# Node stage of layer two, both small layers and the offsets in seven steps of one block; offsets spread over partitions by a repeating DMA

### Which function is being tuned?

```python
h = elu(spline_conv(ones, row, col, basis, idx, stn1_w, stn1_b))     # layer one, 64 features
h = elu(spline_conv(h, row, col, basis, idx, stn2_w, stn2_b))        # layer two: sum / degree + bias, elu
h = elu(h @ stn3_w + stn3_b)                                         # small layer, 64 x 64
t = h @ stn4_w + stn4_b                                              # small layer, 64 x 3
new_pseudo = clip(pseudo + t[col] - t[row], 0.0, 1.0)
basis2, idx2 = spline_basis(new_pseudo)
x = layernorm(x + spline_conv(x, row, col, basis2, idx2, conv_w, conv_b))
```

### What was edited?

The node stage, the small layers and the offsets become part of `last_conv`'s block. They run in seven groups of up to four tiles, in a staggered order over eleven turns: each turn takes one group through each of several operations. The bias of layer two is now added by ScalarE after the transpose, on features, and elu is the larger of y and exp(min(y, 0)) - 1. The offsets are stored to `t_nodes` by group; four DMAs then read `t_nodes` and write `t_row`, each repeating its rows on 32 partitions. The clearing of tiles moves to GpSimd, and the constants of VectorE into the turns. The tile `extra` of layer two is used for layer three too.

```diff
-            finish(nc, sb, sem, (*node_sems, 2), blocks, extra, inv_degree, bt2, FH, hid, "two")
-        with ExitStack() as c3:
-            t_row = sb("t_row", [P, BASE + 2 * TPB, D], F32, c3)
-            t_sb = sb("t_sb", [P, NT, D], F32, c3)
-            x_nodes = sb("x_nodes", [P, NT, FIN], F32, c3)
-            extra = sb("extra3", [P, NT, FIN], F32, c3)
-            apart = sb("apart3", [P, 4, 1024 // (NQ * FIN), NQ, FIN], F32, c3)
-            apart_o = sb("apart_o3", [P, OT, NM // 2, FIN], F32, c3)
-            t_node(nc, sb, ps, sem, hid, wt3, bt3, wt4, bt4, ident, t_sb, t_nodes, x, x_nodes, apart, apart_o)
-            last_conv(nc, sb, ps, sem, held, rec, ovn_i, t_sb, t_nodes, t_blocks, t_row, of_tile, ident, iota,
-                      npid, one, rounds, blocks, extra, hid, ov_lo, ov_hi, wc, x_slots, x, x_nodes, apart, apart_o)
-            finish(nc, sb, sem, (*node_sems, 3), blocks, extra, inv_degree, btc, FIN, None, "three", x_nodes, out)
+            with ExitStack() as c3:
+                t_row = sb("t_row", [P, BASE + 2 * TPB, D], F32, c3)
+                t_sb = sb("t_sb", [P, NT, D], F32, c3)
+                x_nodes = sb("x_nodes", [P, NT, FIN], F32, c3)
+                apart = sb("apart3", [P, 4, 1024 // (NQ * FIN), NQ, FIN], F32, c3)
+                apart_o = sb("apart_o3", [P, OT, NM // 2, FIN], F32, c3)
+                last_conv(nc, sb, ps, sem, held, rec, ovn_i, t_sb, t_nodes, t_row, of_tile, ident, iota, npid, one, rounds,
+                          blocks, extra, hid, inv_degree, bt2, wt3, bt3, wt4, bt4, ov_lo, ov_hi, wc, x_slots, x, x_nodes, apart, apart_o)
+                finish(nc, sb, sem, (*node_sems, 2), blocks, extra[:, :, 0:FIN], inv_degree, btc, x_nodes, out)
...
-        t_quad = agg[0:NQ].rearrange("p f u n -> p (f u n)")[:, 0:BASE * D]
-        row_ps = agg_ps[:, :, :].rearrange("p u (h n) -> p (u h) n", h=2)
-        ROW_COLS = 480
-        ROW_STEPS = BASE * D // ROW_COLS
+        bank = agg_ps[:, :, :].rearrange("p u (h n) -> p (u h) n", h=2)
+        flat = agg[0:FH].rearrange("p f u n -> p (f u n)")
+        wide = NT * P
+        y_t, e_t = flat[:, 0:wide], flat[:, wide:2 * wide]
+        e3_t = basis[0:FH].rearrange("p r t k -> p (r t k)")[:, 0:wide]
+        bt4_knots = sb("bt4_knots", [P, D], F32, c)
...
-            sp.dma_start(t_blocks, t_sb[:, :, :].rearrange("p t d -> p (t d)")).then_inc(blocks_out, 16)
-            sp.wait_ge(blocks_out, 16)
...
+            for i, (a, b) in enumerate(GR):
+                sp.wait_ge(m_t, i + 1)
+                sp.dma_start(t_nodes[a * P:b * P, :].rearrange("(t p) d -> p t d", p=P), t_sb[:, a:b, :]).then_inc(m_stored, 16)
+            sp.wait_ge(m_stored, 16 * NG)
             for q in range(NQ):
-                sp.dma_start(t_quad[q:q + 1, :].rearrange("o (b j d) -> o b j d", b=NT, d=D),
-                             t_blocks[q * Q:(q + 1) * Q, :].rearrange("j (b d) -> b j d", d=D).unsqueeze(0)).then_inc(quad_in, 16)
+                sp.dma_start(t_row[q * Q:(q + 1) * Q, 0:BASE, :].rearrange("p (b j) d -> p b (j d)", j=Q),
+                             t_nodes.rearrange("(b q j) d -> q b (j d)", q=NQ, j=Q)[q:q + 1].to_broadcast([Q, NT, Q * D])).then_inc(t_row_in, 16)
...
+            nc.gpsimd.memset(x_nodes[:, :, :], 0.0).then_inc(x_clear, 1)
+            nc.gpsimd.memset(t_row[:, BASE:BASE + PAIR, :], 0.0).then_inc(x_clear, 1)
+            nc.gpsimd.memset(hot_o[:, :], 0.0).then_inc(x_clear, 1)
+            nc.gpsimd.memset(apart[:, :, :, :, :], 0.0).then_inc(x_clear, 1)
+            nc.gpsimd.memset(apart_o[:, :, :, :], 0.0).then_inc(x_clear, 1)
+            pool.wait_ge(m_stored, 16 * NG)
...
+            def total(i):
+                a, b = GR[i]
+                nch.did(nc.vector.tensor_tensor(hid[:, a:b, :], blocks[:, a:b, 0:FH], extra[:, a:b, :], ALU.add))
+            def mean(i):
+                a, b = GR[i]
+                dve.wait_ge(m_node, i + 1 if i < 2 else 2 * i)
+                nch.did(nc.vector.tensor_tensor(hid[:, a:b, :], hid[:, a:b, :], inv_degree[:, a:b].unsqueeze(2).to_broadcast([P, b - a, FH]), ALU.mult))
+            def low_part(i, of, to, ready, done):
+                ts = slice(GR[i][0] * P, GR[i][1] * P)
+                dve.wait_ge(ready, i + 1)
+                nc.vector.tensor_scalar(to[:, ts], of[:, ts], 0.0, None, ALU.min).then_inc(done, 1)
+            def elu(i, of, e, ready, done):
+                ts = slice(GR[i][0] * P, GR[i][1] * P)
+                dve.wait_ge(ready, i + 1)
+                nc.vector.scalar_tensor_tensor(out=of[:, ts], in0=e[:, ts], scalar=-1.0, in1=of[:, ts], op0=ALU.add, op1=ALU.max).then_inc(done, 1)
+            def shift(i):
+                a, b = GR[i]
+                dve.wait_ge(m_w4, i + 1)
+                nc.vector.scalar_tensor_tensor(out=t_sb[:, a:b, :], in0=got[:, i % 2 * 4, 0:(b - a) * D].rearrange("p (t d) -> p t d", d=D),
+                                               scalar=float(KS - 1), in1=bt4_knots[:, :].unsqueeze(1).to_broadcast([P, b - a, D]),
+                                               op0=ALU.mult, op1=ALU.add).then_inc(m_t, 1)
...
+            def clear():
+                dve.wait_ge(x_clear, 3)
+                dve.wait_ge(m_turned, NG)
+                dve.wait_ge(m_node, 2 * NG)
+                nc.vector.memset(extra[:, :, 0:F], 0.0)
+                nc.vector.memset(spread, 0.0).then_inc(o_spread, 1)
...
+            total(0)
+            total(1)
+            mean(0)
+            nc.vector.tensor_scalar(bt4_knots[:, :], bt4[:, :], float(KS - 1), None, ALU.mult)
+            for s in range(NG + 4):
+                if s + 2 < NG:
+                    total(s + 2)
+                if s + 1 < NG:
+                    mean(s + 1)
+                if s < NG:
+                    low_part(s, y_t, e_t, m_y, m_low)
+                if 0 <= s - 1 < NG:
+                    elu(s - 1, y_t, e_t, m_exp, m_hid)
+                if 0 <= s - 2 < NG:
+                    low_part(s - 2, e_t, e3_t, m_y3, m_low3)
+                if 0 <= s - 3 < NG:
+                    elu(s - 3, e_t, e3_t, m_exp3, m_act3)
+                if 0 <= s - 4:
+                    shift(s - 4)
+                if s == 3:
+                    expand_const()
+                if s == 5:
+                    ident_const()
+                if s == 8:
+                    clear()
+            assert cch.n == CONSTS, cch.n
...
+            dve.wait_ge(m_t, NG)
...
             for i in range(U):
-                if i == 2:
-                    constants(pch)
+                if i == 5:
                     row_nodes(0)
                 t = mask_group(0, i, i, t_col[:, i * G_TILES:(i + 1) * G_TILES, :] if i < G else t_far[:, (i - G) * G_TILES:(i - G + 1) * G_TILES, :])
             ch.need(t)
-            dve.wait_ge(t_row_copied, ROW_STEPS)
+            dve.wait_ge(t_row_in, 16 * NQ)
+            dve.wait_ge(x_clear, 5)
...
+            def with_bias(i, of, bias, to, ready, done):
+                a, b = GR[i]
+                hold(act, ready, i + 1, held["act"])
+                nc.scalar.activation(to[:, a * P:b * P], of[0:FH, 0:(b - a) * P], ACT.Identity, bias=bias[:, :]).then_inc(done, 1)
+            def power(i, e, ready, done):
+                ts = slice(GR[i][0] * P, GR[i][1] * P)
+                act.wait_ge(ready, i + 1)
+                nc.scalar.activation(e[:, ts], e[:, ts], ACT.Exp).then_inc(done, 1)
             take_low(0, PAIR)
+            for s in range(NG + 3):
+                if s < NG:
+                    with_bias(s, bank[:, s % 2], bt2, y_t, m_turned, m_y)
+                if 0 <= s - 1 < NG:
+                    power(s - 1, e_t, m_low, m_exp)
+                if 0 <= s - 2 < NG:
+                    with_bias(s - 2, bank[:, 2 + s % 2], bt3, e_t, m_w3, m_y3)
+                if 0 <= s - 3:
+                    power(s - 3, e3_t, m_low3, m_exp3)
             for i in range(U):
                 one_hot(i, i)
-                if i == 4:
-                    take_row(0)
             take_low(1, G * G_TILES)
             one_hot(U, 0)
-            t_row_flat = t_row[:, 0:BASE, :].rearrange("p t d -> p (t d)")
-            for i in range(ROW_STEPS):
-                act.wait_ge(t_row_ready, i + 1)
-                nc.scalar.copy(t_row_flat[:, i * ROW_COLS:(i + 1) * ROW_COLS], row_ps[:, i % 4, 0:ROW_COLS]).then_inc(t_row_copied, 1)
...
+            def turn_node(i):
+                a, b = GR[i]
+                hold(pe, m_node, min(2 * i + 3, 2 * NG), held["pe"])
+                if i >= 2:
+                    hold(pe, m_y, i - 1, held["pe"])
+                for n in range(a, b):
+                    last = nc.tensor.transpose(bank[0:FH, i % 2, (n - a) * P:(n - a + 1) * P], hid[:, n, :], ident[:, :])
+                last.then_inc(m_turned, 1)
+            def third(i):
+                a, b = GR[i]
+                hold(pe, m_hid, i + 1, held["pe"])
+                if i >= 2:
+                    hold(pe, m_y3, i - 1, held["pe"])
```

(190 more changed lines are left out.)

18 lines of the change are left out of this document (2 added, 16 removed).

### What does the profiler show before the change?

The page is one execution under the profiler, slowest core; times in us unless marked ns, Lnnn a source line. Parts: engine busy times, 40 slices in busy tenths (PEclk is TensorE's granted clock), DMA queues, the critical chain, the costliest instruction groups (busy, mean ns, idle before and its releaser), DMA issues. The chain is left out here.

```text
span 3110.0 us, 72229 instructions
## 1 busy us (share of the span) xinstructions
PE 2095.4 (67%) x24843; PEld 1732.0 (56%) x24843; DVE 1874.0 (60%) x5307; ACT 1182.0 (38%) x1888; POOL 2070.8 (67%) x2136
## 2 busy tenths in 40 slices
PE   5666555555553067388778877777787558988886
PEld 4665455545453044265666665565565347777775
DVE  8887676777674048354545445545444457777774
ACT  3444343333332045133223333322333236666563
POOL 1777777777777633477777777777777337777771
PEclk9955555555555569699999998899899769999998
DMA  2000000000000010221222222222222122222221
GB/s 100 3 3 3 3 3 3 3 3 3 3 3 3 15 39 0 59 55 49 56 55 55 49 55 49 54 55 55 49 56 55 28 20 30 31 25 30 29 30 18
DMA packets 217225, 95.96 MB, mean 31 GB/s; under 512 B 194306, under 2 KB 197736, under 8 KB 216804
## 3 DMA queue, kind: packets, MB, share of 16 engines
q0 software_dynamic: 63904, 47.85, 8.4%
q1 hardware_dynamic: 152892, 42.98, 6.1%
q10 hardware_dynamic: 260, 2.56, 0.2%
HBM read 68.62 MB, written 25.00 MB: 30 GB/s over the span
## 5 line engine op out<-in xcount | busy, mean ns | idle before, releaser
L278 POOL DMA_INDIRECT slots<-record,slot_i x784 | 760.0, 969 | 305.5 <-issue 246.3
L1608 POOL DMA_INDIRECT feattwo<-table,index x800 | 757.1, 946 | 257.8 <-issue 237.9
L1498 PE MATMUL agg_pstwo<-aparttwo,basistwo 128*125 128x256 f32 x1600 | 447.3, 442 | 219.4 <-DVE aparttwo L1327 121.8
L1498 PEld LDWEIGHTS agg_pstwo<-aparttwo,basistwo 128*125 128x125 f32 x1600 | 344.5, 222 | 318.4 <-issue 253.6
L1859 POOL DMA_INDIRECT t_far<-t_nodes,t_index x296 | 358.2, 1210 | 90.2 <-issue 90.2
L531 PE MATMUL lookup<-places,hot_t 128*128 128x75 f32 x1568 | 345.0, 408 | 107.5 <-ACT hot_t L596 107.5
L531 PEld LDWEIGHTS lookup<-places,hot_t 128*128 128x128 f32 x1568 | 327.0, 316 | 130.1 <-issue 130.1
L1327 DVE TENSOR_TENSOR aparttwo<-feattwo,factorstwo 128x1024 f32<-128x1024 f32 x200 | 243.1, 1216 | 259.4 <-DMA feattwo<-table,index 259.4
L1416 ACT COPY aggtwo<-agg_pstwo 125x1024 f32<-125x1024 f32 x200 | 202.4, 1012 | 488.7 <-PE agg_pstwo L1498 488.7
L1516 PE MATMUL rows_pstwo<-aggtwo,wttwo 125*64 125x64 f32 x9728 | 293.7, 222 | 51.9 <-ACT aggtwo L1422 18.6
L1516 PEld LDWEIGHTS rows_pstwo<-aggtwo,wttwo 125*64 125x64 f32 x9728 | 288.7, 138 | 69.1 <-issue 69.0
(11 more groups left out here) (333 smaller groups left out, 3639.1 us busy)
## 6 DMA issues: line engine op xcount, KB each, us to landing
feattwo<-table,index POOLq DMA_INDIRECT x800, 2.4
x_slots<-x_part SPq DMA_DIRECT2D x25, 512.0 KB
apart<-x_slots SPq DMA_DIRECT2D x400, 32.0 KB
slots<-record,slot_i POOLq DMA_INDIRECT x784, 2.1
slots<-zeros SPq DMA_DIRECT2D x1, 5544.0 KB, 21.6
t_far<-t_nodes,t_index POOLq DMA_INDIRECT x296
apart_o<-x_slots SPq DMA_DIRECT2D x208, 8.0 KB
rec<-slots SPq DMA_DIRECT2D x12, 224.0 KB, 2.5
```

The source lines that it names most:

```text
L278: pool.indirect_dma_start(slots, bass.IndirectOffsetOnAxis(ap=slot_i[:, u, j:j + 1], axis=0), record[:, u, j, :], None).then_inc(sent[u], 16)
L1498: last = nc.tensor.matmul(agg_ps[:K, at, j * NQ * F:(j + 1) * NQ * F], basis[:, i % 2, j, :], apart[:, i % 2, j].rearrange("p q f -> p (q ...
L1608: pool.indirect_dma_start(feat[:, h.feat, j, :], None, table, bass.IndirectOffsetOnAxis(ap=index[:, h.feat, j:j + 1], axis=0)).then_inc(ca ...
```

### How fast was the old version?

| stretch | us from the start |
|---|---|
| last copy of sums of layer two (ScalarE) to the first add of `finish` (VectorE) | 2455.2 to 2462.3 |
| `finish`, VectorE and ScalarE | 2462.3 to 2472.3 |
| `t_node`, up to the offsets in `t_sb` | 2472.5 to 2504.4 |
| store of `t_nodes` and change of block | 2504.4 to 2513.8 |
| three parts and eight groups of lookups, with 4.5 us of constants on VectorE in the middle (2524.57 to 2529.09) | 2514.2 to 2544.0 |
| `t_row` by TensorE and ScalarE | 2542.0 to 2547.4 |
| first positions on VectorE, then the loop | 2547.45 on |

### Faster or slower?

Change in run time: -0.79%.

The changed kernel took 3084.96 us, the median of four runs from 3082.73 to 3089.78 us, against 3111.04 us for the kernel before (3105.96 to 3113.27 us). The ratio is 0.9921, with a 95% interval of 0.9903 to 0.9938: 26.1 us faster. Timed a second time beside other kernels, it took 3086.13 us against 3110.90 us, a ratio of 0.9919 (0.9905 to 0.9932). The profiled execution took 3082.73 us, and its span is 3081.0 us.

What follows compares the result with a forecast made beforehand. The stretch from the second layer's last sums to the third layer's first offsets, overlapped by nothing, was taken to bound the kernel. 21.5 + 8 + 2 - 3, some 29 us less, gave 3081 us, range 3068 to 3096.

Steps and rivals of the forecast that it cites:

- the stretch bounds and nothing overlaps it: Second layer's last sums to third layer's first offsets, 2462.3 to 2547.45 us: what shortens it shortens the kernel.
- the offsets come after 30 us: Node stage: middle steps of 3.5 us and a ramp at either end, offsets by 2492.5, parts 21.5 us earlier.
- TensorE's share of a middle turn, 3.5 us: Node stage, per group of four tiles: transposes 0.9, third layer about 1.0, fourth 1.7 us, TensorE having the most work.
- the turns would hide one engine behind another: Node stage: TensorE has the most work per group, so middle steps take 3.5 us, about 30 us with ramps.
- the store, the block and the parts fold into 1.5 us behind the offsets: Between offsets and lookups: offsets by 2492.5, their parts by 2494 us, where the parts ended at 2515.67 before.
- the constants and the wait for `t_row` give 8 us: Lookups: constants, some 4.5 us, move into node-stage slack; VectorE's 3.45 us wait goes; another 8 us off.
- one-hot matrices built ahead give 2 us: Start of the lookups: the first one-hot can be built ahead, an estimated gain of 2 us.
- 3 us go to more waits between engines: New block: 3 us of the gain given back for more waits between engines.
- the sum of some 29 us: Whole stretch: 21.5 + 8 + 2 - 3, some 29 us less, giving 3081 us.
- the repeating DMAs run at 69 GB/s or, at worst, at 16: Spreading offsets into t_row: 18 us at half of 138 GB/s; at 16, 75 us, about 3135 us; chance of slower 0.04.

### Why was the prediction right in its sum and wrong in one term?

The main cause of the measured 26 us, with some half of it, is that the node stage and the lookups no longer stand in different blocks with a whole store between them. Put back alone, the second block and the single store cost 12.8 us in the stretch from the first add to the first positions: 9.5 us of wait for the store and the block, and 3.1 us in the lookups, 2.2 of them because the first lookup's one-hot matrices can no longer be built ahead. The full account of the 27.7 us by which that stretch is shorter (85.19 to 57.45 us) is, by pieces of the traces: joining 13.1 us (9.98 and 3.10), the node stage 6.9 us, the constants moved out of the lookups 4.3 us (lookups of 28.33 us before, 24.05 us with the constants moved but two blocks), and the wait for `t_row` 3.45 us. The node stage and the constants are read from the traces; neither was put back alone. Outside the stretch nothing gained: the medians moved by 26.1 and, in a second comparison, 24.8 us.

That the stretch bounds and nothing overlaps it: right. What left the stretch left the time, within the scatter: with the third layer in bf16 as well, the stretch was 6.4 us shorter and the median 5.9 us. With the two blocks put back, or the spreading of the offsets by TensorE, the medians lost more than the stretch, 17.7 for 12.8 and 8.3 for 6.1 us; why was not found.

That the offsets come after 30 us: this step failed; it took 35.25 us from the first add to the last offset, and the parts came 16.9 us earlier, not 21.5. The term that was mis-sized is TensorE's share of a middle turn, 3.5 us; the transposes of two such turns start 4.68 us apart:

```profile
2476.07 1.06 PE L2361 MATMUL agg_ps<-ident,hid 128*64 128x128 f32 x4
...
2480.75 1.06 PE L2361 MATMUL agg_ps<-ident,hid 128*64 128x128 f32 x4
```

Most of it is the third layer, put at 1.0 us a group. That price was read from a line of the kernel before whose four records, two groups, took 1.93 us. The view by windows of the kernel before shows the clock granted just there, and just after:

```profile
2478.00:2479.90 1.90, 1.89 (x5) 0.42 (x4) 0.83 (x2) 0.55 (x2) 0.52 (x1) 1.00 0.00 0
2479.90:2484.00 4.10, 3.38 (x5) 0.75 (x6) 3.29 (x5) 1.50 (x3) 0.00 (x0) 0.62 0.00 0
2484.00:2488.00 4.00, 4.00 (x6) 0.69 (x6) 3.25 (x5) 1.66 (x3) 0.00 (x0) 0.50 0.00 0
```

A line is the stretch, its length, busy us and instructions of TensorE's matmuls, of weight loads, VectorE, ScalarE and GpSimd, then the granted clock as a share of full, the DMA share and GB/s. The price came from the one short window at 1.00; the rest of that layer ran at 0.50 or between. The changed kernel was granted 0.91 from 2467.2 to 2471.3 us, and then 0.50 to the end of its node stage at 2498.6 us:

```profile
2473.00:2478.00 5.00, 5.00 (x13) 1.64 (x12) 3.02 (x7) 3.61 (x7) 0.00 (x0) 0.50 0.00 0
2478.00:2483.00 5.00, 5.00 (x16) 2.60 (x14) 4.14 (x17) 2.83 (x6) 0.00 (x0) 0.50 0.05 6
2483.00:2488.00 5.00, 5.00 (x14) 2.51 (x13) 3.42 (x11) 2.35 (x6) 0.00 (x0) 0.50 0.07 2
2488.00:2493.00 5.00, 5.00 (x18) 3.37 (x17) 2.00 (x6) 2.48 (x5) 0.00 (x0) 0.50 0.05 1
```

From 2473 to 2493 us TensorE's matmuls count as busy all the time, with VectorE at 2.0 to 4.1 and ScalarE at 2.4 to 3.6 us of 5, and the clock stays at 0.50, the 1.2 GHz level. A group's third layer takes 1.97 us there, 1.0 us more than assumed, which over six full groups is some 6 us, where 5 were missed. The clock is not all of it: with the stagger undone, also at 0.50, the groups followed every 1.71 us, so that by these rows an estimated 0.7 us of the 1.0 go with the clock and 0.3 with the turns. What the stage takes at 1.00 was not tried. That TensorE's work set most of the pace was shown by taking some away: with the third layer alone in bf16 it took 0.62 us a group, at a granted clock of 0.50, and the offsets came after 29.03 us. The Trainium skill, "TensorE: Matmul & The Clock Gate", section "What's actually happening", gives the same two levels, 1.2 and 2.4 GHz. By these the trace agrees: two of these records took 1.97 us at 0.50, where four took 1.93 us at 1.00.

That the turns would hide one engine behind another: the prediction built its 30 us on it, and it was worth 0.8 us. With the stagger alone undone the stretch took 58.20 against 57.41 us, and the kernel 3086.73 against 3086.13 us. The stagger took 2.7 us of idle time from TensorE, but the same 97 records of its matmuls then took 30.0 us and not 27.8; why is not shown. The 6.9 us of the node stage come with groups instead of whole tiles, by the traces: the transposes start 1.8 us after the first add and not 10.3 us. That was read from the timelines and not tried alone.

That the store, the block and the parts fold into 1.5 us behind the offsets: right, 1.25 us.

That the constants and the wait for `t_row` give 8 us: right, 4.3 and 3.45 us. Spreading the offsets by TensorE again, alone, brought back a wait of 5.35 us.

That one-hot matrices built ahead give 2 us: right, 2.2 of the 3.1 us that the lookups lost with two blocks. That 3 us go to more waits between engines: no piece of the traces stands for it. That the sum of some 29 us met the 27.7 us of the stretch was in part luck: the 4.6 us too much for the offsets and parts were nearly made up by the 3 us that were given back and not lost, and by 1.1 us more from the lookups.

That the repeating DMAs run at 69 GB/s or, at worst, at 16: they ran at 151 to 217 GB/s and ended some 10 us ahead of need. Of the slow slices behind the 16, the one at 2505 to 2508 us, 14 GB/s, was the store in runs of 12 bytes; these DMAs move runs of 384. The Trainium skill, "DMA: Bandwidth & Descriptors", section "Specifications", wants 512 bytes a transfer for line rate, which would let 384 be slower. No run here bears that out: the load of `wt_last` in the kernel before, 130 packets of some 3.9 KB, moved at some 70 to 150 GB/s, no faster than these.

### What carries over to other kernels?

A boundary between stages costs what the next stage could have done ahead of it, and a store that only has to land before a later reader: look for those two first, and for the stagger last. Before pricing matmuls of a new order from an old row, read the clock granted in that row's own window, and give a second price at the other level: here the row's 1.00 had become 0.50 some 4 to 6 us later, and the new stage had more than 0.50 for 4 of its 35 us. In the stage where TensorE was the busiest, undoing the order of turns cost 0.8 us, and taking 1.35 us of its work from each group gained 6.2 us.

### What did the runs show of the hardware?

TensorE was busy with fp32 matmuls in all of 20 us, from 2473 to 2493 us, and its granted clock stayed at 0.50 throughout. In the lookups, whose bf16 matmuls start at 2500.3 us, it was 0.50 up to 2503 us, 0.59 from 2503 to 2506 us and 1.00 from 2506 us on.

The store of all offsets, 3,200 runs of 12 bytes, landed 8.9 us after its issue in the kernel before, though the DMA view shows almost no packets later than 4 us after the issue. The stores by group, of up to 512 such runs, landed after 3.2 us.

Medians of one and the same kernel, on two chips, differed by 6 us (3092.71 and 3086.73 us, four and five runs), more than a difference of 0.8 us in the stretch; the kernel before took 3111.02 and 3110.90 us beside them. In single traces the start of the stretch lay between 2460.7 and 2466.5 us in kernels that are alike up to there. Differences below 0.2% were settled by the length of the stretch in the traces, which repeated to 0.2 us, and not by the medians.
